# Attention matrices from 49-row Grams, with scaled features instead of scaled matrices, on one core

**Trace summary.** One profiled execution on the slowest core, in us unless ns is written; L12 is line 12 of the kernel. 1 busy time (PEld: TensorE's weight loads), 2 busy tenths in 40 slices (PEclk: granted clock), 3 DMA queues, 4 the chain that ended last, 5 costly groups with the idle time before them and its releaser, 6 DMA issues.

```text
span 854.1 us, 18632 instructions
## 1 busy us (share of the span) xinstructions
PE 635.7 (74%) x3918; PEld 528.4 (62%) x3919; DVE 500.8 (59%) x1890; ACT 441.5 (52%) x1585; POOL 414.3 (49%) x563
## 2 busy tenths in 40 slices
PE   3788830079999996177999838889868742999993
PEld 2566620079999996133455427778767742988893
DVE  4588761047777776899125536676847751445452
ACT  2566621059999996045422326566624431656662
POOL 4057777747888887654200101121205772555553
PEclk9756655579999998589999969898855655999998
DMA  6711112123333332532101163343221224333230
GB/s 242 224 40 55 55 52 79 54 67 92 96 92 90 87 93 60 182 130 87 43 1 43 58 218 120 114 124 112 65 99 70 102 103 125 92 92 93 83 93 12
DMA packets 75588, 79.81 MB, mean 93 GB/s; under 512 B 12052, under 2 KB 63256, under 8 KB 75156
## 3 DMA queue, kind: packets, MB, share of 16 engines
q1 hardware_dynamic: 64836, 55.95, 21.9%
q0 software_dynamic: 10704, 23.33, 8.0%
HBM read 46.57 MB, written 33.13 MB: 93 GB/s over the span
## 4 chain that ended last, share of the span: by engine, by line
PE 27%; DVE 9%; DMA 7%; issue 6%; ACT 3%; SPq 3%; POOL 2%; DVEq 1%; POOLq 0%; ACTq 0%
PE ps L1158 5%; PE ps L1039 4%; PE ps L1023 4%; DMA gu_y<-attention_x 4%; PE ps L1110 2%; ACT catB L670 2%; DVE stat L1200 2%; PE ps L1112 1%; POOL out L591 1%; SPq L478 1%; DVE X L1497 1%; PE ps L1144 1%; PE ps L951 1%; PE ps L965 1%; PE ps L923 1%
## 5 line engine op out<-in xcount | busy, mean ns | idle before, releaser
L1023 PE MATMUL ps<-xT,uT 128*128 128x128 f32 x1288 | 174.9, 280 | 0.7
L1023 PEld LDWEIGHTS ps<-xT,uT 128*128 128x128 f32 x1288 | 159.5, 195 | 4.0 <-issue 3.5
L587 POOL DMA_INDIRECT expert_results<-O,dest x105 | 109.3, 1040 | 29.4 <-issue 24.5
L1015 PE MATMUL ps<-ident,XB 128*128 128x128 f32 x161 | 45.1, 280 | 71.1 <-DMA XB<-expert_slots 71.1
L1433 DVE SCALAR_TENSOR_TENSOR hid<-ps,uT,gate 128x128 f32<-128x128 f32 x210 | 63.8, 346 | 50.5 <-ACT gate L769 49.5
L893 ACT ACTIVATE gram_dn<-ps 128x128 f32<-128x128 f32 x256 | 66.5, 314 | 50.4 <-PE ps L1158 50.3
L775 ACT ACTIVATE hid<-ps,uT 128x128 f32<-128x128 f32 x224 | 63.9, 368 | 45.3 <-PE ps L1023 45.3
L561 POOL DMA_INDIRECT expert_slots<-travel,pos x63 | 60.5, 961 | 53.5 <-DVE pos L1358 34.9
L752 ACT ACTIVATE xT<-ps 128x128 f32<-128x128 f32 x161 | 45.5, 283 | 75.6 <-PE ps L1015 64.7
L1158 PE MATMUL ps<-gu_y,travel 113*128 113x256 f32 x192 | 62.9, 472 | 26.6 <-DMA gu_y<-attention_xf 15.1
L591 POOL DMA_INDIRECT out<-O,dest x56 | 55.3, 987 | 54.1 <-POOL dest L572 32.4
(11 more groups left out here) (253 smaller groups left out, 1322.7 us busy)
## 6 DMA issues: line engine op xcount, KB each, us to landing
XB<-expert_slots SPq DMA_DIRECT2D x56, 130.0 KB
XB<-expert_slots SPq DMA_DIRECT2D x105, 66.0 KB
travel<-expert_results SPq DMA_DIRECT2D x14, 448.0 KB, 4.1
travel<-attention_x SPq DMA_DIRECT2D x48, 98.0 KB
travel<-attention_xf SPq DMA_DIRECT2D x32, 98.0 KB
gu_y<-attention_xf SPq DMA_DIRECT2D x32, 98.0 KB
gu_y<-in_wtab SPq DMA_DIRECT2D x1, 3088.0 KB, 16.5
X<-in_x SPq DMA_DIRECT2D x1, 2688.0 KB, 9.0
```

Of the source, the lines that this page charges most:

```text
L587: po.indirect_dma_start(out=results, out_offset=bass.IndirectOffsetOnAxis(ap=dest[u][:, 0:1], axis=0), in_=O[u % OUT_SLOTS][:, :], in_offs ...
L1015: nc.tensor.transpose(ps[u % 2][:, 0:BLK], XB[u][:, 0:C], ident[:, :]).then_inc(s["T"], 1)
L1023: ins = mm(ps[2 + u % 4][:, c * BLK:(c + 1) * BLK], WB[u % W_SLOTS][:, c * P:(c + 1) * P], xT[u % 2][:, :], start=True, stop=True)
```

**Timings so far.**

| quantity | value |
|---|---|
| time, median of 3 runs | 857.11 us (849.29 to 859.09) |
| the profiled execution: its own time | 855.96 us |
| the profiled execution: span | 854.1 us |
| mean granted TensorE clock | 0.819 |
| TensorE busy over the span | 635.7 us (74%) |
| VectorE busy | 500.8 us (59%) |
| ScalarE busy | 441.5 us (52%) |
| GpSimd busy | 414.3 us (49%) |
| Gram matmuls (L1158), first start to last | 505.6 to 613.4 us |

**Task.**

```python
def _attn(feat):                                   # feat: (128 images, 128 channels, 49 pixels)
    a = feat / (jnp.linalg.norm(feat, axis=1, keepdims=True) + EPS_ATTN)
    a = jax.nn.relu(jnp.einsum('bcn,bdn->bcd', a, a))
    a = a / (jnp.sum(a, axis=1, keepdims=True) + EPS_ATTN)
    return a
xf = xm.reshape(b, c, h * w)
a1 = _attn(xf)
x_5 = jnp.einsum('bcd,bdn->bcn', a1, xf)
a2 = _attn(x_0.reshape(b, c, h * w))
x_6 = jnp.einsum('bcd,bdn->bcn', a2, xf)
return _cbr(x_0 + x_5 + x_6, w6)
```

**Change tried.** The Grams become 49-row matmuls, one image each, alternating between partitions 0 to 48 and 64 to 112 and between two PSUM banks. The spread copies `apart`, their loads and their zeroing are gone. The matrices are no longer scaled or added: VectorE scales the features by the inverse sums into `xs`, one copy for each kind, and TensorE accumulates both kinds' products. Each product matmul streams its 49 columns twice, into the image's place in the bank and the next image's place; the next image's product then overwrites the latter.

```diff
-                    sp.dma_start(apart[u][k][rows, :, h, :], images).then_inc(a_ld[u], 16)
...
             def grams(c, u, k_th):
-                pe.wait_ge(a_ld[u], 128 * k_th)
-                for b in range(PAIRS):
-
-                    wait_from(pe, a_relu, 4 * (c - 1) + b + 1)
+                pe.wait_ge(a_ld[u], 64 * k_th)
+                for pair in range(2):
+
+                    wait_from(pe, a_relu, 4 * (c - 1) + 2 * pair + 2)
                     for k in range(2):
-                        ins = mm(ps[b][:, 2 * k * P:2 * (k + 1) * P], att[u][k][0:64 + NPIX, b, :],
-                                 apart[u][k][0:64 + NPIX, b, :, :], start=True, stop=True)
-                    ins.then_inc(a_gram, 1)
+                        for q in range(2):
+                            at = (2 * k + q) * P
+                            last = k == 1 and q == 1
+
+                            low = att[u][k][0:NPIX, 2 * pair + q, :]
+                            ins = mm(ps[2 * pair][:, at:at + P], low, low, start=True, stop=True)
+                            if last:
+                                ins.then_inc(a_gram, 1)
+                            high = att[u][k][64:64 + NPIX, 2 * pair + q, :]
+                            ins = mm(ps[2 * pair + 1][:, at:at + P], high, high, start=True, stop=True)
+                            if last:
+                                ins.then_inc(a_gram, 1)
 
             def apply(c, u):
 
                 wait_from(pe, a_z, c - 1)
-                for b in range(4):
-                    if b % 2 == 0:
-                        pe.wait_ge(a_xs, 2 * c + b // 2 + 1)
+                pe.wait_ge(a_xs, c + 1)
+                for b in (0, 2, 1, 3):
                     for i in range(2):
                         at = image_of(b, i)
-                        image = xf[:, ds(CB * c + at, 1), :].squeeze(1)
-                        ins = mm(ps[4 + u][:, at * NPIX:(at + 1) * NPIX], gram[u][:, 4 * b + i, :], image,
-                                 start=True, stop=True)
+                        wide_out = ps[4 + u][:, at * NPIX:(at + 2) * NPIX].rearrange("p (t n) -> p t n", n=NPIX)
+                        for k in range(2):
+
+                            ins = mm(wide_out, gram[u][:, 4 * b + 2 * k + i, :],
+                                     xs[u][:, k, :, at].unsqueeze(1).to_broadcast((P, 2, NPIX)),
+                                     start=k == 0, stop=k == 1, skip_group_check=True)
                 ins.then_inc(a_app, 1)
...
-            def column_scale(c, u):
...
-            def add_matrices(c, u):
...
+            def scale_features(c, u):
+                q = Chain(ve, a_vec, 2 * c)
+                ve.wait_ge(a_relu, 4 * c + 4)
+                q.order(v.tensor_scalar(ginv[u][:, :], gsum[u][:, :], EPS_ATT, None, ALU.add))
+                q.order(v.reciprocal(ginv[u][:, :], ginv[u][:, :]))
+
+                wait_from(ve, a_app, c - 1)
+                v.tensor_tensor(xs[u], xf[:, :, ds(CB * c, CB)].unsqueeze(1).to_broadcast((P, 2, NPIX, CB)),
+                                ginv[u][:, :].rearrange("p (k b) -> p k b", k=2).unsqueeze(2).to_broadcast((P, 2, NPIX, CB)),
+                                ALU.mult).then_inc(a_xs, 1)
 
             def add_products(c, u):
                 ve.wait_ge(a_app, c + 1)
-                z = uT[:, :].rearrange("p (n b) -> p b n", b=B)[:, ds(CB * c, CB), :]
-                v.tensor_tensor(z, z, ps[4 + u][:, 0:CB * NPIX].rearrange("p (b n) -> p b n", n=NPIX),
+                z = uT[:, :].rearrange("p (n b) -> p n b", b=B)[:, :, ds(CB * c, CB)]
+                v.tensor_tensor(z, z, ps[4 + u][:, 0:CB * NPIX].rearrange("p (b n) -> p n b", n=NPIX),
                                 ALU.add).then_inc(a_z, 1)
```

More of the change, by code:

```diff
@@ L66 @@
 CHUNKS = B // CB
-VEC_FIRSTS = (4, 2)
-KA = 2 + sum(VEC_FIRSTS)
 PAIRS_X = (ROW + 1) // 2
@@ L152, in build @@
         rb_s = [sb(f"rb{r}", [P, E]) for r in range(2)]
-        gu_y12 = sb("gu_y12", [P, max(E * EXPERT_W[0], 2 * SIDE * PW, E * EXPERT_W[1] + 3 * CB * C)])
+        gu_y12 = sb("gu_y12", [P, max(E * EXPERT_W[0], 2 * SIDE * PW)])
         gu_s = [gu_y12[:, 0:E * EXPERT_W[r]] for r in range(2)]
@@ L193, in build @@
                 for k in range(2)] for u in range(2)]
-        apart_cols = [gu_y12[:, E * EXPERT_W[1] + i * 2 * ATT_W:E * EXPERT_W[1] + (i + 1) * 2 * ATT_W] for i in range(3)]
-        apart_cols.append(travel[:, 4 * ATT_W:6 * ATT_W])
-        apart = [[apart_cols[2 * u + k].rearrange("p (m h c) -> p m h c", h=2, c=C) for k in range(2)] for u in range(2)]
+        XS_AT = 4 * ATT_W
+        XS_W = 2 * CB * NPIX
+        xs = [travel[:, XS_AT + u * XS_W:XS_AT + (u + 1) * XS_W].rearrange("p (k n b) -> p k n b", k=2, b=CB) for u in range(2)]
         A2g = sb("A2g", [P, GW])
@@ L300, in build @@
         a_ld = [sem(f"a_ld{u}") for u in range(2)]
-        a_zero, a_inv, a_first, a_gram, a_relu, a_xs, a_app, a_z, a_vec = (sem(n) for n in ("a_zero", "a_inv", "a_first", "a_gram", "a_relu", "a_xs", "a_app", "a_z", "a_vec"))
+        a_gram, a_relu, a_xs, a_app, a_z, a_vec = (sem(n) for n in ("a_gram", "a_relu", "a_xs", "a_app", "a_z", "a_vec"))
         d_w6 = sem("w6_scaled")
@@ L316, in image_of @@
         def image_of(bank, i):
-            return bank + CB // 2 * i
-        def firsts(h):
-            return [8 * h + m for m in (0, 1, 4, 5)]
+            return 2 * (bank // 2) + i + PAIRS * (bank % 2)
         SPLIT = ((0, HALF), (HALF, ROW))
@@ L488, in _ @@
                 if g == GROUPS - 2:
-                    sp.wait_ge(a_zero, 2)
+                    sp.wait_ge(c_add, GROUPS)
                     stored(c_a2o)
@@ L638, in _ @@
             over_groups_ahead(po, conv_step)
[L640 to L653, removed]
             send(1)
@@ L892, in relu_step @@
                     for m in range(4):
+                        k, i = divmod(m, 2)
+                        at = CB * k + image_of(b, i)
                         ins = act.activation(gram[u][:, 4 * b + m, :], ps[b][:, m * P:(m + 1) * P], ACT.Relu,
-                                             accum_out=gsum[u][:, 4 * b + m:4 * b + m + 1])
+                                             accum_out=gsum[u][:, at:at + 1])
                     ins.then_inc(a_relu, 1)
@@ L1162, in _ @@
-            xf = catB[:, :].rearrange("p (n b) -> p b n", b=B)
+                        for q in range(2):
[9 more added lines that the diff above has]
+                                ins.then_inc(a_gram, 1)
@@ L1578, in add_matrices @@
-            def add_matrices(c, u):
[L1579 to L1587, removed]
+            xf = catB[:, :].rearrange("p (n b) -> p n b", b=B)
@@ L1589, in add_products @@
             def add_products(c, u):
                 ve.wait_ge(a_app, c + 1)
-                z = uT[:, :].rearrange("p (n b) -> p b n", b=B)[:, ds(CB * c, CB), :]
-                v.tensor_tensor(z, z, ps[4 + u][:, 0:CB * NPIX].rearrange("p (b n) -> p b n", n=NPIX),
+                z = uT[:, :].rearrange("p (n b) -> p n b", b=B)[:, :, ds(CB * c, CB)]
+                v.tensor_tensor(z, z, ps[4 + u][:, 0:CB * NPIX].rearrange("p (b n) -> p n b", n=NPIX),
                                 ALU.add).then_inc(a_z, 1)
-            column_scale(0, 0)
@@ L1596, in _ @@
-            add_matrices(0, 0)
+            scale_features(0, 0)
             def att_step(c, u):
-                column_scale(c, u)
+                scale_features(c, u)
                 add_products(c - 1, 1 - u)
-                add_matrices(c, u)
             att_step(1, 1)
```

**Forecast.** A ring of TensorE and transfers bound the attention stage before, TensorE after: 16 chunks of 6.2 us plus some 6 is 105 against 117 us; with the start 2 us earlier, 857 - 14 = 843 us, range 829 to 866.

**After the run.** Slower: a run takes 1.2% more time than it did.

| quantity | before | after |
|---|---|---|
| time, median of 4 runs | 856.73 us (849.29 to 859.09) | 866.65 us (865.39 to 867.26) |
| ratio to before, 95% interval | | 1.0117 [1.0077, 1.0158] |
| the profiled execution: its own time | 855.96 us | 867.26 us |
| the profiled execution: span | 854.1 us | 865.5 us |
| mean granted TensorE clock | 0.819 | 0.835 |

What follows compares the result with a forecast made beforehand.

Steps and rivals of the forecast that it cites:

- The loads hold the stage, and halving them takes the wait away: Attention stage: Grams 5.4 us, issue 2.9 and landing 4.8 bind two chunks (13.4 us); four transfers a chunk end the waits.
- The two halves run side by side, 1.9 us a chunk, 2.3 with switching: Attention Grams: with both row halves overlapping, 16 take 8 x 0.24 = 1.9 us a chunk; 2.3 us allowed for switching shapes.
- The start of the stage: Start of the attention stage: 2 us earlier by fewer transfers.
- ScalarE and VectorE are not the bound: Attention stage: ScalarE's 16 evacuations take 4.0 us a chunk, not the bound; VectorE swaps 14 matrix operations for one wide product.
- 16 products of 98 columns, still held by their weights at 0.12 us an instruction, 3.8 us a chunk: Attention products on TensorE: weights still set 0.12 us an instruction, so products take 3.8 us a chunk instead of 1.9.
- the sum: Attention stage: chunk about 6.2 us, TensorE bound; 16 x 6.2 = 99, plus some 6 us, is 105 against 117.
- The way to the other side that was named: Attention stage: halves don't overlap, Grams 3.8 us, chunk 7.7, stage 129, kernel 868 us; slower by over 1% given 0.17.

**Why the prediction was wrong.**

The forecast was 843 us, from 857, with 829 to 866 as its range; measured were 866.65 us, 1.2% slower than before and just above that range. The main cause is the read of the scaled features. The product matmuls stream columns that lie 32 bytes apart, and with 98 of them an instruction takes 0.185 us instead of 0.12; a chunk has 32 such instructions, 5.9 us, so that a chunk takes 7.9 us, set by TensorE alone, against 6.7 before. With only the layout changed, so that an image's columns are neighbours, the instruction took 0.117 us, the chunk 5.76, and the kernel 838.45 us, 2.4% faster than before. Two other measurements bound the cause: 49 columns cost 0.12 us in either layout at full clock, and 98 columns 512 bytes apart cost 0.184 us. It takes both: 98 columns, and columns that lie apart.

- "The loads hold the stage, and halving them takes the wait away": right. The chain of waits after has no transfer once the stage has started, and before it spent 2.9 us on issuing and 4.8 on landing in every two chunks.
- "The two halves run side by side, 1.9 us a chunk, 2.3 with switching": right, 1.99 us measured. The start of the stage came 0.9 us earlier, not 2.
- "ScalarE and VectorE are not the bound": right. VectorE was busy a quarter of the time (10.0 of 40 us), ScalarE half of it (21.2) and TensorE all of it.
- "16 products of 98 columns, still held by their weights at 0.12 us an instruction, 3.8 us a chunk": this is the step that failed. It took the 0.12 us of 49 columns over to 98 without asking how the columns are read. They took 5.9 us. Of the 4.0 us that the products grew over the 1.9 before, 1.9 are the doubled number of instructions, which was in the sum, and 2.1 the strided read, which was not: 16 x 2.1 = 34 us by this count, and 28 us by the run with the layout alone changed. With 5.9 us for the products and the measured 2.0 for the Grams the same sum gives 16 x 7.9 + 6 = 132 us for the stage, and 132.4 were measured. With the start 2 us earlier it would make 870 us of the kernel; the rest of the difference to 866.65 lies mostly behind the stage, where the kernel took 2.6 us less, 1.5 of them in the next matmuls, which met the full clock.
- The way to the other side that was named, Grams that don't overlap, a chunk of 7.7 us and 868 us (867 by its own terms with the start 2 us earlier), gave nearly the measured time by luck, for a reason that was false: the Grams overlapped.
- Not considered at all: the clock. The sum took the full clock for granted. It was granted, but only with the second streaming. With the columns streamed once, the clock lay at 0.50 in nearly the whole stage with TensorE shown busy without a gap, a chunk took 10.7 us and the kernel 908.67 us. With only the Grams and their loads changed it also lay at 0.50, a chunk took 7.3 us and the kernel 855.68, against 856.42 for the kernel before run beside it: the waits saved were given back to the clock. The doubled columns are thus not ballast; in the changed kernel they are worth 42 us, and with an image's columns side by side 69 (907.41, one run, against 838.45).

The Trainium skill, in "SBUF — State Buffer", Door 1: The DMA port swizzle, says that SBUF has lines of 16 bytes and that each access which crosses to a new line pays a penalty. The traces agree for 98 columns at full clock, 0.185 us at 32 bytes apart and 0.184 at 512 against 0.117 with neighbours. With 49 columns no penalty showed: 0.124 us at 32 bytes apart and 0.123 with neighbours at full clock, and kernels of 908.67 and 907.41 us, which ran nearly the whole stage at half clock. The Trainium skill, in "TensorE: Matmul & The Clock Gate", What's actually happening, says that the throttled state is the default and activity releases it. The stretches at 0.50 with TensorE shown busy for all of 20 us show that a busy row in the profile is not by itself a released clock.

Why the clock stays low with 49 columns and rises with 98 isn't shown beyond the fact; what is shown is that in the changed kernel nothing else was altered between the two. When streaming twice was put on the old form of the stage (new Grams, summed matrices), the clock rose only in part, 0.50 to 0.74 over 20 us. TensorE waited 1.4 us for the matrices of a chunk where it was up, and in a later stretch without a wait it lay at 0.50. The kernel took 860.63 us against 859.20 for the one before, ratio 1.0012 [0.9992, 1.0033].

**What to carry to other kernels.**

Price the stream of a small matmul with the layout that it reads, and with the number of columns that it will have. The instructions here behave as if the larger of two parts counted, one that doesn't depend on the columns (0.12 us at full clock) and the stream: 98 neighbouring float32 columns cost no more than 49 (0.117 us), 98 columns 32 bytes apart did (0.185 us), and 49 columns 32 bytes apart didn't (0.124 us). A layout that one engine writes and TensorE then reads many times should favour TensorE where the writer has room: 0.5 us more on VectorE bought 2.1 us of TensorE a chunk. When a change makes matmuls smaller, read the granted clock of the stage before the busy time is believed: the cheaper Grams alone were worth nothing here, at half clock (855.68 us, against 856.42 for the kernel before).

**What the runs showed of the hardware.**

- Two 49-row float32 Grams, one from each half of the partitions into a bank each, started within 0.01 us, a pair every 0.11 us at full clock and every 0.21 us at half clock.
- TensorE busy for 20.00 of 20 us with 49-row Grams and 49-column products stayed at a granted clock of 0.50 in nearly every stretch; the same stage with 98-column products had 1.00 from 520 us on. Ninety-eight columns are not enough by themselves: with the new Grams and half as many products, of 98 columns each, the clock was 0.50 from 580 to 600 us, again with 20.00 us busy.
- At full clock a product instruction took 0.123 us with 49 neighbouring columns and 0.124 with 49 columns 32 bytes apart; 0.117 with 98 neighbouring columns, 0.185 with 98 at 32 bytes and 0.184 with 98 at 512 bytes apart. At half clock it took 0.218 us with 49 columns in either layout, and 0.23 with 98 columns 512 bytes apart. The price of a strided read showed with 98 columns at full clock, and hardly at half.
- A stage that ends at full clock helps the next: the first matmuls of the second mixture's routing, behind the attention, took 1.84 us at a clock of 1.00 after the change and 3.37 us at 0.50 before it, in the same 14 instructions.
